# Four-layer attention and feed-forward kernel: the last three stages merged into one pipeline

### What is the reference?

```python
# layer 1 attention, 16 heads of 8; context attends to the sequence, with a mask
x = x + L1_xattn(ctx, layernorm(x), Wq, bq, Wk, bk, Wv, bv, Wo, bo)
...
# layer 3 attention, on xn = layernorm(x)
z = self_attn(xn, Wq1, Wk1, Wv1);        a = layer_norm(xn + z, g1, b1)
z = cross_attn(a, ctx, Wq2, Wk2, Wv2);   a = layer_norm(a + z, g2, b2)
z = relu(a @ fc1 + b1) @ fc2 + b2
x = x + layer_norm(a + z, g3, b3)
# layer 3 feed-forward, on xn = layernorm(x), x_prev = xn shifted by one token
r = sigmoid((mu_r * xn + (1 - mu_r) * x_prev) @ W_r.T)
k = (mu_k * xn + (1 - mu_k) * x_prev) @ W_k.T
x = x + r * (square(relu(k)) @ W_v.T)
```

### Which lines change?

The three stages of layer 3 become one, `tail_stage`, with one pipeline of 48 units on every engine: units 0 to 15 are the pairs of self attention, 16 to 31 of cross attention, 32 to 47 of the MLP and feed-forward. PSUM banks of the attention are used again by the feed-forward, with waits at its first pair. Its steps get other lags and another order. X is stored in six pieces, as the tiles are finished. In the second attention TensorE alternates between the two batches.

```diff
+STORES = ((0, 8), (8, 16), (16, 24), (24, 28), (28, 30), (30, 32))
...
@@ attention1_stage, project
-                for b in range(2):
-                    r = slice(64 * b, 64 * b + 64)
+                for weight, at, src in (("a1_wq", 256, xT), ("a1_wk", 384, cK)):
                     for g in range(2):
-                        c = slice(64 * g, 64 * g + 64)
-                        nc.tensor.matmul(pA[r, 256 + T * g:256 + T * g + T], w("a1_wq")[:, c],
-                                         xT[:, p, r], start=True, stop=True)
-                        i = nc.tensor.matmul(pA[r, 384 + T * g:384 + T * g + T], w("a1_wk")[:, c],
-                                             cK[:, p, r], start=True, stop=True)
+                        for b in range(2):
+                            r = slice(64 * b, 64 * b + 64)
+                            i = nc.tensor.matmul(pA[r, at + T * g:at + T * g + T],
+                                                 w(weight)[:, 64 * g:64 * g + 64], src[:, p, r],
+                                                 start=True, stop=True)
@@ attention1_stage, product_v
-                    for b in range(2):
-                        r = slice(64 * b, 64 * b + 64)
-                        for j in range(4 * g, 4 * g + 4):
+                    for j in range(4 * g, 4 * g + 4):
+                        for b in range(2):
+                            r = slice(64 * b, 64 * b + 64)
...
@@ tail_stage (attention3_stage twice, mlp_shift3_stage and store_stage before)
+    L, C, M = 3, NU, 2 * NU
+        pH, pD, pN, pR, pK, pW = pQ, pV, pT, pO, pL, pS[:, 0]
...
+        def in_mlp(fn):
+            return lambda u, p: fn(u - M, p) if u >= M else None
...
+            for lo, hi in STORES:
+                sp.wait_ge(s_end, hi // 2)
+                sp.dma_start(out[:, lo:hi], X[:, lo:hi, :]).then_inc(s_stored, 16)
+            sp.wait_ge(s_stored, 16 * len(STORES))
...
-            pipeline(dve, NU, [(6, finish), (2, lambda u, p: norm.vector_shift(dve, u, p)), (1, add_h),
-                               (3, lambda u, p: last.vector_shift(dve, u, p)), (2, affine)], straight=True)
+            pipeline(dve, 3 * NU, [
+                (L + 2, in_both(nonzero)), (L + 5, in_both(lambda u, p, i2: n_out.vector_shift(dve, u, p))),
+                (2, in_self(lambda u, p: n_in.vector_shift(dve, u, p))), (L + 4, in_both(add_z)),
+                (1, in_self(add_rows)), (L + 2, in_both(softmax)), (L + 5, in_both(affine)),
+                (L + 3, in_mlp(affine_z)), (L + 2, in_mlp(lambda v, p: norm.vector_shift(dve, v, p))),
+                (L + 1, in_mlp(add_h)), (L + 6, in_mlp(finish)),
+                (L + 3, in_mlp(lambda v, p: last.vector_shift(dve, v, p)))], straight=True)
...
-            pipeline(act, NU, [(5, gates), (0, take_xt), (2, apply), (4, take_nt), (0, relu), (3, apply_last)],
-                     straight=True)
+            pipeline(act, 3 * NU, [
+                (L + 3, in_both(exps)), (L + 1, in_mlp(relu)), (L + 1, in_both(take_qk)), (L + 1, in_both(take_v)),
+                (1, in_self(lambda u, p: combine.weigh_pair(act, u))), (L + 4, in_mlp(apply_last)), (L, take_xt),
+                (L + 5, in_both(apply_out)), (2, in_self(apply_in)), (L + 2, in_mlp(apply_z)),
+                (L + 3, in_both(take_pt)), (L + 5, in_mlp(gates)), (L + 4, in_mlp(take_nt))], straight=True)
...
-            pipeline(pe, NU, [(0, transpose_x), (1, output), (4, transpose_n), (6, product), (0, hidden),
-                              (4, mixes)], straight=True)
+            pipeline(pe, 3 * NU, [
+                (L + 4, in_both(product_v)), (L + 6, in_mlp(product)), (L + 5, in_mlp(mixes)), (L, transpose_x),
+                (L + 1, in_mlp(output)), (L + 2, in_both(first_rows)), (L + 3, in_both(transpose_p)),
+                (L + 4, in_mlp(transpose_n)), (L + 1, in_both(scores)), (L, in_both(project)),
+                (L, in_mlp(hidden))], straight=True)
```

More of the change, by code:

```diff
@@ L1383, in tile_of, with tail_stage @@
     return t[:, 2 * u + k, :]
-def attention3_stage(net, cross):
+def tail_stage(net):
     nc, X, Y, R, w = net.nc, net.X, net.Y, net.R, net.w
     SCALE = 8 ** -0.5
-    i2 = "2" if cross else "1"
-    x_in = Y if cross else R
-    L = 0 if cross else 3
+    L, C, M = 3, NU, 2 * NU
     with ExitStack() as ctx:
-        sb, ps, sem = opener(net, ctx, "c3" if cross else "s3")
+        sb, ps, sem = opener(net, ctx, "t3")
         xT = sb("xT", [P, 2, 2 * P])
-        cT = sb("cT", [P, 2, 2, P]) if cross else None
+        cT = sb("cT", [P, 2, 2, P])
         qk = sb("qk", [P, 2, 2, 2 * P])
@@ L1410, in attention3_stage @@
         y = sb("y", [P, 2, 2, D])
+        h, z = sb("h", [P, 2, 2 * P]), sb("z", [P, 2, 2, D])
+        xs = sb("xs", [P, 2, 2, D])
+        sT = sb("sT", [P, 2, 2, 4, T])
+        mu = sb("mu", [P, 2])
+        wr, wk = sb("wr", [P, 2, D]), sb("wk", [P, 2, D])
+        r, k1, k2, o = [sb(n, [P, 2, 2 * D]) for n in ("r", "k1", "k2", "o")]
         pX, pQ, pV = [ps(n, [P, 512]) for n in ("pX", "pQ", "pV")]
@@ L1419, in attention3_stage, with in_self, in_cross, in_both @@
             "pt", "pt_out", "o", "rden", "y", "gain", "bias")]
-        combine = None if cross else Combine(net, net.routing, sem)
-        n_in = None if cross else PairNorm(net, sb, sem, "nin")
-        n_out = PairNorm(net, sb, sem, "nout")
+        s_h, s_hs, s_ho, s_z, s_zg, s_x = [sem(n) for n in ("h", "h_out", "h_down", "z", "z_gain", "x")]
+        s_mu, s_mix, s_nt, s_nts, s_r, s_rs, s_k, s_k1, s_k2, s_w, s_ro, s_end = [sem(n) for n in (
+            "mu", "mixed", "nt", "nt_out", "r", "r_out", "k", "k1", "k2", "w", "r_times_w", "end")]
+        combine = Combine(net, net.routing, sem)
+        n_in, n_out = PairNorm(net, sb, sem, "nin"), PairNorm(net, sb, sem, "nout")
+        norm, last = PairNorm(net, sb, sem, "norm"), PairNorm(net, sb, sem, "last")
+        s_stored = sem("stored")
         s_cT = [sem("cT_even"), sem("cT_odd")]
         block = ctx.enter_context(nc.Block())
+        def in_self(fn):
+            return lambda u, p: fn(u, p) if u < C else None
+        def in_cross(fn):
+            return lambda u, p: fn(u - C, p) if C <= u < M else None
+        def in_both(fn):
+            return lambda u, p: fn(u, p, "2" if u >= C else "1") if u < M else None
+        def in_mlp(fn):
+            return lambda u, p: fn(u - M, p) if u >= M else None
+        def x_in(u, t):
+            return tile_of(R, u, t) if u < C else tile_of(Y, u - C, t)
         @block.sync
@@ L1429, in _, with load_context @@
             ctxT = net.dram["ctxT"].rearrange("n d t -> d n t")
[L1431 to L1435, removed]
+            def load_context(v, p):
+                if v >= 2:
+                    sp.wait_ge(s_v, C + v - 1)
+                sp.dma_start(cT[:, p], ctxT[:, 2 * v:2 * v + 2, :]).then_inc(s_cT[p], 16)
@@ L1437, in _ @@
+            pipeline(sp, NU, [(0, load_context)], straight=True)
+            out = net.dram["out"].rearrange("(i b) t d -> (b t) i d", b=2)
+            for lo, hi in STORES:
+                sp.wait_ge(s_end, hi // 2)
+                sp.dma_start(out[:, lo:hi], X[:, lo:hi, :]).then_inc(s_stored, 16)
+            sp.wait_ge(s_stored, 16 * len(STORES))
         @block.gpsimd
         def _(pool):
+            n_in.setup(pool)
             nc.gpsimd.memset(Pr[:, :, :, :], 0.0).then_inc(s_zero, 1)
@@ L1440, in _ @@
             nc.gpsimd.memset(V[:, :, D:D + 1], 1.0).then_inc(s_ones, 1)
+            nc.gpsimd.memset(sT[:, :, 1, :, 0:1], 0.0).then_inc(s_ones, 1)
             n_out.setup(pool)
[L1442 to L1452, removed]
+            norm.setup(pool)
@@ new lines, in _, with gather @@
+            last.setup(pool)
+            def gather(u, p):
+                for t in range(2):
+                    combine.gather(2 * u + t)
+            pipeline(pool, 3 * NU, [
+                (2, in_self(lambda u, p: n_in.pool_rstd(pool, u, p))), (0, in_self(gather)),
+                (L + 4, in_both(lambda u, p, i2: n_out.pool_rstd(pool, u, p))),
+                (L + 2, in_mlp(lambda v, p: norm.pool_rstd(pool, v, p))),
+                (L + 3, in_mlp(lambda v, p: last.pool_rstd(pool, v, p)))], straight=True)
@@ L1454, in _ @@
         @block.vector
         def _(dve):
+            for n, (m, wn) in enumerate((("f3_mr", "f3_wr"), ("f3_mk", "f3_wk"))):
+                dst = (wr, wk)[n]
+                nc.vector.tensor_scalar(mu[:, n:n + 1], w(m), -1.0, 1.0, ALU.mult, ALU.add).then_inc(s_mu, 1)
+                nc.vector.tensor_scalar(dst[:, 0, :], w(wn), w(m), None, ALU.mult).then_inc(s_mix, 1)
+            dve.wait_ge(s_mu, 2)
+            for n, wn in enumerate(("f3_wr", "f3_wk")):
+                dst = (wr, wk)[n]
+                nc.vector.tensor_scalar(dst[:, 1, :], w(wn), mu[:, n:n + 1], None, ALU.mult).then_inc(s_mix, 1)
@@ L1459, in add_rows, with nonzero @@
                 n_in.vector_moments(dve, u, p, lambda t: tile_of(X, u, t))
-            def nonzero(u, p):
```

(182 more changed lines are left out.)

108 lines of the change are left out of this document (2 added, 106 removed).

### Where does the old version spend its time?

How to read it: one execution, slowest core, us unless ns; L and a number is a source line. 1 busy time by engine, 2 the same in 40 slices (tenths; PEclk the granted TensorE clock), 3 DMA queues, 4 the chain that set the end, 5 groups by cost and what they waited for, 6 DMA issues and landing times. The chain is left out here.

```text
span 1813.0 us, 44016 instructions
## 1 busy us (share of the span) xinstructions
PE 1407.7 (78%) x14972; PEld 1090.2 (60%) x14972; DVE 1086.5 (60%) x3255; ACT 826.2 (46%) x2117; POOL 545.6 (30%) x994
## 2 busy tenths in 40 slices
PE   6999979984799984089986999953298747586875
PEld 3677645552577764079985888842277635464654
DVE  4788748896888877234445666466011147766543
ACT  1666636664566654222223455510033357564543
POOL 4455411111211006700008444037400088312211
PEclk9999975686899985589997999965599966687778
DMA  4332300000000001157752111001266511010001
GB/s 142 123 117 104 115 9 2 3 3 2 23 21 20 23 22 39 52 170 204 205 164 58 41 40 38 18 26 48 87 194 192 153 45 37 11 39 10 1 1 47
DMA packets 111128, 120.12 MB, mean 66 GB/s; under 512 B 12656, under 2 KB 88432, under 8 KB 110832
## 3 DMA queue, kind: packets, MB, share of 16 engines
q1 hardware_dynamic: 83184, 91.67, 16.8%
q0 software_dynamic: 8192, 16.79, 3.3%
q10 hardware_dynamic: 19584, 9.44, 1.8%
HBM read 81.16 MB, written 36.70 MB: 65 GB/s over the span
## 5 line engine op out<-in xcount | busy, mean ns | idle before, releaser
L2245 PE MATMUL e_H<-e_xT,e_w_up 128*128 128x256 f32 x736 | 174.6, 385 | 0.0
L2091 DVE COPY e_xT<-e_pX 128x256 f32<-128x256 f32 x72 | 30.6, 425 | 215.5 <-PE e_pX L2234 215.5
L2245 PEld LDWEIGHTS e_H<-e_xT,e_w_up 128*128 128x128 f32 x736 | 137.0, 194 | 16.3
L2255 PE MATMUL e_pY<-e_w_down,e_h 128*128 128x128 f32 x992 | 124.6, 277 | 15.4 <-ACT e_h L2167 14.5
L2255 PEld LDWEIGHTS e_pY<-e_w_down,e_h 128*128 128x128 f32 x992 | 119.5, 192 | 27.1 <-issue 19.3
L2156 ACT ACTIVATE e_silu<-e_H 128x256 f32<-128x256 f32 x120 | 42.5, 382 | 163.8 <-DVE e_y L2111 89.7
L2287 POOL DMA_INDIRECT slots_in<-R,r_put x96 | 92.2, 960 | 40.0 <-issue 28.4
L2234 PE MATMUL e_pX<-W,e_rows 128*128 128x128 f32 x144 | 28.6, 281 | 95.0 <-DMA e_rows<-slots_in 93.7
L477 ACT ACTIVATE a_PT<-a_ST 128x1024 f32<-128x1024 f32 x64 | 65.5, 1024 | 79.0 <-PE a_ST L544 79.0
L432 DVE TENSOR_REDUCE a_mx<-a_S 128x8 f32<-128x1024 f32 x64 | 78.1, 1221 | 34.1 <-PE a_S L517 33.9
L2167 ACT ACTIVATE e_h<-e_H,e_w_down 128x256 f32<-128x256 f32 x128 | 50.1, 474 | 85.4 <-DMA e_w_down<-in_f_dram 55.5
(11 more groups left out here) (414 smaller groups left out, 4068.8 us busy)
## 6 DMA issues: line engine op xcount, KB each, us to landing
slots_in<-Y SPq DMA_DIRECT2D x32, 512.0 KB, 2.9
e_w_up<-in_f_dram SPq DMA_DIRECT2D x40, 384.0 KB, 3.2
e_w_down<-in_f_dram SPq DMA_DIRECT2D x32, 322.0 KB, 3.2
e_rows<-slots_in SPq DMA_DIRECT2D x72, 128.0 KB, 2.8
slots_out<-e_y ACTq DMA_DIRECT2D x72, 128.0 KB, 2.9
e_w_up<-in_f_dram SPq DMA_DIRECT2D x32, 256.0 KB, 3.4
e_w_down<-in_f_dram SPq DMA_DIRECT2D x40, 192.0 KB, 3.1
a_cK<-in_ctxT_dram SPq DMA_DIRECT2D x64, 64.0 KB, 1.9
```

Source lines behind the costliest of these rows:

```text
L2245: i = nc.tensor.matmul(H[:, banks * p + b, CHUNK * c:CHUNK * (c + 1)], up[:, p, at:at + P], xT[:, p, :], start=True, stop=True)
L2255: i = nc.tensor.matmul(pY[:, D * s:D * s + D], h[:, p, c, P * s:P * s + P], down[:, p, D * c:D * (c + 1)], start=(c == 0), stop=(c == HC - 1))
```

### How long did it take before?

| | before |
|---|---|
| median of three runs | 1812.54 us |
| the profiled execution's own time | 1814.79 us |
| its span | 1813.0 us |
| PE (TensorE matmul) busy | 1407.7 us, 78% |
| DVE (VectorE) busy | 1086.5 us, 60% |
| ACT (ScalarE) busy | 826.2 us, 46% |
| POOL (GpSimd) busy | 545.6 us, 30% |

### Did it help?

Run time went down by 3.8%.

The kernel after takes 1741.49 us (median of four runs, 1739.88 to 1746.46) against 1812.51 us before: 0.9617 of the time, 95% interval 0.9575 to 0.9659, 71 us less. The profiled execution took 1739.88 us.

The account below looks back on a forecast made before the run. It took separate pipeline fills and drains, and in the feed-forward a chain through VectorE and ScalarE, to bound the tail. Sum: 1812.5 - 12 (cross attention) - 26 (feed-forward) - 6.5 (store) - 3 (alternation) = 1765 us, range 1735 to 1792.

Parts of the forecast that it names:

- Merging the cross attention is worth 12 us: Tail, self to cross attention: merging saves 18 us at the steady pace, counted as 12 us with part of the pairs at the lower clock.
- The reserve for the lower clock: Cross attention: some pairs would run at the lower clock, 1.8 times slower, so 12 us were counted, not 18.
- The feed-forward would still need 18 us to fill and drain: Feed-forward: 99 us for 16 pairs plus 18 us of drain, 117 us where it took 143, a gain of 26 us.
- a chain inside one iteration: Feed-forward pair: of 7.02 us TensorE works 4.56; the other 2.5 us are a chain through VectorE and ScalarE.
- the busiest engine sets the period: Feed-forward, new order: each chain link gets its own iteration, so a pair takes about 4.9 us at full clock, 8.2 at lower.
- Half of the feed-forward's time would be at the lower clock: Feed-forward: half of the time at each clock level makes 6.2 us per pair, 99 us for 16 pairs.
- The rival, that denser work would hold the lower clock: Tail: denser TensorE work holds the lower clock throughout, 1830 us; chance of slower by over 1% 0.02.
- The store, 6.5 us: End of the kernel: only two tiles remain to be stored after the last addition, not all of X, 6.5 us less.
- The alternation, at most 3 us: Second attention: interleaved matmuls of the two batches may overlap a little; VectorE is nearly as full, so 3 us allowed.

### Why was the prediction right about the direction and the range, and where its terms missed?

The main cause of the 71 us is the removal of the two pipeline boundaries inside layer 3, where the prediction counted less. From the last input normalisation of the self attention to the first mixing matmul of the feed-forward the kernel took 127.4 us before and 96.3 us after. With the merge but the old feed-forward order it took 95.3 us, with the new order but no merge 125.7 us, and with the alternation alone 126.8 us: these 31 us belong to the merge and to nothing else. Some 19 of them were idle time of TensorE (three waits of 9.64, 3.20 and 6.93 us at the starts of the two stages) and 13 were matmuls that ran at the lower clock before. Second comes the order of the feed-forward steps (22 us alone, 19 us on top of the merge), then the alternation in the second attention (9 us in its stage, 12 us over the whole kernel), then the store in pieces (7 us against one store at the same place, 9 us with the barrier in front of it). The parts hardly interact: the order alone gave 22 us, everything but the order 50 us, 72 together, and the whole change 69 to 71 us.

Point by point:

- *Merging the cross attention is worth 12 us: 18 us of fill and drain, less a part because some pairs would run at the lower clock.* Between the landmarks of the forecast, the last matmul of the self attention and the last of the cross attention, the kernel took 80.6 us before and 67.3 after (1561.16 to 1628.43), a gain of 13. The pairs kept their 3.88 us. The reserve for the lower clock was not needed where it was meant: the merged cross attention ran at the full clock until its own drain. Over both boundaries TensorE was granted 0.74 of full speed before, 0.75 with the new order alone, 0.90 with the merge and the old order and 0.89 after, so it is the merge that gave the clock back. The Trainium skill, in "TensorE: Matmul & The Clock Gate", section "What's actually happening", says of the gate that "the default state is throttled, and activity releases the throttle"; by that rule removing idle time gives clock back as well, and the averages agree (0.74 and 0.89), though in the fill of the feed-forward (1620 to 1640) the clock stood at the lower level after the merge too.
- *The feed-forward would still need 18 us to fill and drain, 117 us in all, a gain of 26 us.* This is the term of the sum that missed most. From the last matmul of the cross attention to the end of the last addition the kernel took 142.9 us before and 107.3 after, a gain of 36. The first mixing matmul came 29.1 us behind the last matmul of the cross attention before and 12.0 us behind it after, because in one pipeline the fill of the feed-forward runs under the drain of the cross attention. Those 17 us are the second boundary. Of its 26 us the forecast leaves some 8 for it, as its shorter periods alone make 18 (16 pairs of 6.2 us, where they took 7.34 on average before). Where one cuts between the two terms matters: cut at the last projection of the cross attention (1646.5 and 1610.5) the gains are 20 and 30 us, with the same sum.
- *The feed-forward pair is limited by a chain inside one iteration; with the new order the busiest engine sets the period, 4.9 us at the full clock.* The first half held: with the new order alone the period fell from 7.02 to 5.85 us and the 15 periods from 110.1 to 89.0 us. The second half is the step that failed. A ring between two engines remained: TensorE's product waits for VectorE's product with the gate, which stands behind the addition of h, which waits for TensorE's output. TensorE idled 0.92 us in each turn. With that one VectorE step moved ahead, the period was 5.01 us, the 15 periods took 76.4 us and the kernel 1728.47 us, 13 us less. The 4.9 us were thus the right bound of the engine and not of the kernel.
- *Half of the feed-forward's time would be at the lower clock, 6.2 us per pair on average.* The average came out at 6.1 us (91.6 over 15). That was luck, two errors that cancel: a longer period at the full clock, 5.85 us, and a granted clock of 0.89, far above half of the time at each level.
- *The rival, that denser work would hold the lower clock and make the kernel slower.* No run shows it. The granted clock over the feed-forward pairs was 0.83 with the old order, 0.91 with the new one, 0.83 with the merge and the old order (whose waits the merge leaves as they are), 0.89 in the kernel after, and 0.96 with the ring removed, where TensorE is densest. The same code with only the second attention changed had 0.80, so 0.03 of this is scatter.
- *The store, 6.5 us.* It was worth 7 us against one store within the same pipeline, and 9.2 us with its barrier.
- *The alternation, at most 3 us, since VectorE is nearly as full.* It was worth 8.6 us in its stage. The term was too small. In a period of 6.33 us TensorE worked without a gap, and VectorE waited 0.62 and 0.44 us for it in two periods looked at, so VectorE was not the limit. With the alternation such waits are 0.33 and 0.20 us and the period is 6.05 us: over 32 tiles some 9 us. The Trainium skill, in "TensorEngine Tiling (Array Packing)", section "Key Properties", says that different tiles of the array can load weights and multiply in parallel; 16 instructions of 64 columns that took 0.89 us batch by batch took 0.62 us alternating between the two halves of the output partitions, which agrees with it.

The sum was 47.5 us where 71 were measured, 75 between the two traces. Of the 27 us between forecast and traces, 10 lie in the feed-forward with its fill, 6 in the second attention, 3 in the store, 1 in the cross attention, and 8 in stretches outside these terms, 6 of which are the scatter of the first 460 us. So the kernel landed well inside the range, near its fast end, with each of the four terms too small.

### What carries over to other kernels?

A boundary between two pipelined stages costs more than the idle time that it shows: here three waits of TensorE, 20 us in all, stood at two boundaries that were worth 31 us, as much of the work around them ran at the lower clock. Look behind the first wait of a stage as well: here another of 3.20 us followed, for a load that was issued only when the stage began. After a reordering, do not take the busiest engine's work for the period: walk the order of each engine's list from a wait back to itself, and look for a ring through two engines, such as a step that frees a bank standing behind one that waits for later output. When two engines are both nearly full, the wait that the other one has left, times the number of tiles, bounds the gain: here some 0.5 us over 32 tiles, 17 us, of which 9 were won.

### What did the runs show of the hardware that was not expected?

Over these long stretches the granted clock rose with the density of TensorE's work: 0.74 to 0.89 where two gaps went, 0.83 to 0.91 and to 0.96 where the waits inside a feed-forward pair went. It is not a rule for each short stretch: from 1620 to 1640 in the kernel after TensorE was busy for 15.48 of 20 us, at the lower level throughout, and from 1580 to 1600 for 16.65 of 20 us at the full level.

In the alternated matmuls the duration of each instruction in the trace is the same as before (median 222 ns for those of the projections in both kernels); only the distance from one to the next shrank, from 56 ns (0.89 us over 16) to 39 ns (0.62 over 16). The sum of durations therefore doesn't show such a gain; the time from group to group does.
